# The DRAM scratch of a relative attention, laid out by partition and then by tile

## What was changed

The scratch of a head holds `(partition, tile, column)` instead of `(tile, partition, column)`. The four rows of 2,560 bytes that a partition writes now lie one behind the other, and are written as one run of 10,240 bytes. The read takes the same elements in the same order from their new places: 512 runs of 2,048 bytes. Sizes, buffers, waits and queues are as before.

```diff
-        rows = [scratch[u].rearrange("(t p c) -> p t c", p=P, c=WIN) for u in range(AHEAD)]
-        slanted = [bass.AP(scratch[u].tensor, P - 1, [[WIN - 1, P], [P * WIN, TB], [1, S]]) for u in range(AHEAD)]
+        rows = [scratch[u].rearrange("(p t c) -> p (t c)", p=P, c=WIN) for u in range(AHEAD)]
+        slanted = [bass.AP(scratch[u].tensor, P - 1, [[TB * WIN - 1, P], [WIN, TB], [1, S]]) for u in range(AHEAD)]
...
-                    act.dma_start(rows[g % AHEAD], pc[g % KEPT][:]).then_inc(out_done[g % AHEAD], 16)
+                    act.dma_start(rows[g % AHEAD], pc[g % KEPT][:].rearrange("p t c -> p (t c)")).then_inc(out_done[g % AHEAD], 16)
```

## The program it belongs to

```python
def _relative_shift(x):
    b, h, s, _ = x.shape
    x = jnp.pad(x, ((0, 0), (0, 0), (0, 0), (1, 0)))
    x = x.reshape(b, h, s + 1, s)
    return x[:, :, 1:, :].reshape(b, h, s, s)
...
content_score = jnp.einsum('bhsp,bhtp->bhst', q + u, k)
pos_score = jnp.einsum('bhsp,htp->bhst', q + v, pos)
pos_score = _relative_shift(pos_score)
score = (content_score + pos_score) / jnp.sqrt(jnp.float32(P))
weights = jax.nn.softmax(score, axis=-1)
out = jnp.einsum('bhst,bhtp->bhsp', weights, val)
```

## The kernel as it stood

| what | value |
|---|---|
| time, median of 3 runs | 2863.41 us (2854.82 to 2896.49) |
| the profiled execution's own time | 2845.15 us |
| its span on the slowest core | 2843.3 us (cores: 2811.6 to 2843.3) |
| busy share of the span: TensorE, VectorE, ScalarE, GpSimd | 77%, 67%, 62%, 45% |
| DMA, whole span | 377.42 MB, mean 133 GB/s, 191108 packets |
| DMA, 100 to 300 us | 303 GB/s, engines busy all of the time |
| DMA, 1100 to 1200 us (after the attention) | 14 GB/s, engines busy 10% |
| write of a head, issue to landing, median | 10.3 us |
| read of a head, issue to landing, median | 9.9 us |

### One profiled run, no edit

One profiled execution on the slowest core, in us unless ns is written; L12 is line 12 of the kernel. 1 busy time (PEld: TensorE's weight loads), 2 busy tenths in 40 slices (PEclk: granted clock), 3 DMA queues, 4 the chain that ended last, 5 costly groups with the idle time before them and its releaser, 6 DMA issues. The chain is left out here.

```text
span 2843.3 us, 49684 instructions; the slowest of 8 cores (2811.6 to 2843.3 us)
## 1 busy us (share of the span) xinstructions
PE 2180.5 (77%) x17330; PEld 1265.0 (44%) x17330; DVE 1909.4 (67%) x3203; ACT 1753.0 (62%) x3536; POOL 1289.8 (45%) x837
## 2 busy tenths in 40 slices
PE   3788888788878877577777777695988889798855
PEld 1444444444444432344444444373655546465532
DVE  2667677666767674299999999324856758576641
ACT  2778777777777755466666676333756656465512
POOL 3454454444445313288888888101432425233220
PEclk7899999999999998799999999796999989898966
DMA  4999999999999970111111100202222222213100
GB/s 137 285 315 299 303 316 307 294 308 305 294 301 320 291 242 3 24 25 14 27 13 28 13 13 2 55 18 84 57 81 67 72 68 67 71 48 88 31 6 19
DMA packets 191108, 377.42 MB, mean 133 GB/s; under 512 B 19718, under 2 KB 38028, under 8 KB 188940
## 3 DMA queue, kind: packets, MB, share of 16 engines
q1 hardware_dynamic: 121836, 203.76, 27.0%
q10 hardware_dynamic: 69024, 170.48, 18.1%
HBM read 161.84 MB, written 168.03 MB: 116 GB/s over the span
## 5 line engine op out<-in xcount | busy, mean ns | idle before, releaser
L673 POOL TENSOR_TENSOR l1a_prob<-l1a_ex,l1a_rec 128x1024 f32<-128x1024 f32 x256 | 514.8, 2011 | 104.8 <-ACT l1a_rec L641 103.8
L1079 DVE CUSTOM_DVE_ANT_0 l0a_s<-l0a_cps_psum,l0a_rel 128x512 f32<-128x512 f32 x512 | 350.6, 685 | 284.1 <-PE l0a_cps_psum L945 150.0
L1043 ACT ACTIVATE l0a_pc<-l0a_pps_psum 128x640 f32<-128x640 f32 x512 | 358.3, 700 | 160.2 <-PE l0a_pps_psum L935 159.2
L1036 ACT ACTIVATE l0a_ex<-l0a_s,l0a_ntop 128x512 f32<-128x512 f32 x512 | 365.8, 715 | 93.2 <-DVE l0a_ntop L1079 90.2
L1086 DVE COPY l0a_et<-l0a_tps_psum 128x512 f32<-128x512 f32 x512 | 352.8, 690 | 46.6 <-PE l0a_tps_psum L953 44.1
L633 ACT ACTIVATE l1a_ex<-l1a_s_psum 128x1024 f32<-128x1024 f32 x256 | 262.7, 1027 | 194.6 <-PE l1a_s_psum L567 194.3
L604 DVE TENSOR_REDUCE l1a_top<-l1a_s_psum 128x128 bf16<-128x1024 f32 x256 | 310.4, 1213 | 26.0 <-PE l1a_s_psum L560 26.0
L953 PE MATMUL l0a_tps_psum<-model_ident,l0a_ex 128*128 128x128 f32 x2048 | 318.6, 280 | 3.5 <-DVE l0a_et L1086 2.8
L880 POOL TENSOR_SCALAR l0a_high<-l0a_x,l0a_marks 128x512 f16<-128x512 f32 x96 | 150.0, 1563 | 372.6 <-ACT l0a_x L1010 372.6
L611 DVE TENSOR_REDUCE l1a_total<-l1a_ex 128x128 f32<-128x1024 f32 x256 | 309.0, 1207 | 2.4 <-ACT l1a_ex L633 2.4
L567 PE MATMUL l1a_s_psum<-l1a_top,l1a_minus 128*128 128x512 bf16 x512 | 156.5, 388 | 160.4 <-DVE l1a_top L604 160.4
(11 more groups left out here) (340 smaller groups left out, 4230.6 us busy)
## 6 DMA issues: line engine op xcount, KB each, us to landing
scratch<-l0a_pc ACTq DMA_DIRECT2D x128, 1280.0 KB, 10.3
l0a_rel<-scratch SPq DMA_DIRECT2D x128, 1024.0 KB, 9.9
l2fa_swappedk<-l2fa_rawk SPq DMA_DIRECT2D x192, 64.0 KB, 2.0
l2fa_swappedq<-l2fa_rawq SPq DMA_DIRECT2D x192, 64.0 KB, 2.0
l2f_wqkv<-in_L_ffn_Wqkv SPq DMA_DIRECT2D x6, 1536.0 KB
l2f_vev<-l2fa_v SPq DMA_DIRECT2D x48, 128.0 KB, 2.3
l1f_w<-in_L_ffn_w SPq DMA_DIRECT2D x16, 256.0 KB, 6.4
l2f_wo<-in_L_ffn_Wo SPq DMA_DIRECT2D x6, 512.0 KB
```

Source lines behind the costliest of these rows:

```text
L673: nc.gpsimd.tensor_tensor(prob[n % PROBS][:].rearrange("p b q -> p q b"), ex[n % EXS][:], rec[n % EXS][:].rearrange("p (q b) -> p q b", b= ...
L1036: nc.scalar.activation(ex[g % EXS][t][:], s[t][:], ACT.Exp, scale=-1.0, bias=ntop[:, g % 2, t:t + 1]).then_inc(ex_ready, 1)
L1043: nc.scalar.activation(pc[g % KEPT][:, t, :], p_ps[:, first_col:first_col + WIN], ACT.Copy).then_inc(pc_ready, 1)
L1079: nc.vector.tensor_tensor_reduce(s[t][:], c_ps[t % 2][:], rel[g % RINGS][:, t, :], 1.0, 3.0e38, ALU.add, ALU.min, ntop[:, g % 2, t:t + 1]) ...
```

## A guess before measuring

DMA transfers were taken to set the attention's pace, or stand within 4% of what does. Saving 0.26 us a head, 34 us over 128 heads, partly lost to matmul waits, gave 2,830 us, range 2,755 to 2,885 us.

## Timing with the edit

The kernel now needs 1.0% more time.

The change made the kernel slower: 1.0102 of the time before (95% interval 1.0067 to 1.0138, 20 runs of each kernel). The medians over all runs, 2914.65 us against 2869.71 us, differ by more because they count every run, also those in which the cores of one die had a lower clock; the ratio leaves such runs out. The profiled executions took 2845.15 us before and 2873.32 us after.

What follows compares the result with a forecast made beforehand.

Steps and rivals of the forecast that it cites:

- All of it lies on the path if transfers set the pace: Relative attention: the whole saved engine time, 0.26 us a head, 34 us over 128 heads, would shorten the kernel.
- The saving per packet: Scratch writes: a tenth of 109 ns, 11 ns, is fixed per packet; 384 of 512 such costs go each head.
- The bound on what can come back: Relative attention: at most the score's wait for the read tile, 59.4 us in 77 heads, 99 us over 128.
- The neighbouring addresses: Scratch reads: four runs of one partition side by side in DRAM may help a little, balancing gain lost to matmul waits.
- The way to the other side: Attention transfers: reads at 140 ns, writes gaining nothing, cost 0.45 us a head, 57 us in all; kernel about 2,920 us.

## Review

### Why the prediction was wrong

**What was forecast.** 2,830 us, a gain of about 1.2%, with a chance of 0.08 for a loss of over 2%. Measured was a loss of 1.0% (interval 0.7% to 1.4%). That it lies within 2%, to which 0.58 was given, owes nothing to the mechanism that was forecast.

**The main cause.** With its runs merged, a head's write is served by each DMA engine in one block (in one stretch of 3 us it had 99.6% of the engines' time and a waiting read 1.3%) and takes turns less often with the read in the other queue: at least four of the 16 engines worked for each of the two in 0.18 of the time, not 0.31. So the times from a read's issue to its landing spread, from a standard deviation of 1.49 to one of 2.34 us, and 80 of 864 reads took over 14 us instead of 8. The score of a head waits for its read, and the write and the read of three heads later hang on that score; the waits for late reads rose from 87 to 107 us for a core in 800 us. Behind such waits TensorE's granted clock fell, and it stood at its lower level of 1.2 GHz for 82 us of the 800 instead of 50. Two measurements show that run length beside a second queue is the cause. With the new addresses and the old runs of 2,560 bytes the time was that of before (ratio 1.0000, interval 0.9956 to 1.0044). With both transfers issued from one queue, long and short runs took the same time (0.9876 and 0.9877).

**The step that failed.** The prediction took the saved engine time as a saving of the kernel: "All of it lies on the path if transfers set the pace", and it took DMA engines that are 97 to 99% busy, and a need of 7.5 us in a pace of 7.8 us a head, as a sign that they do. The saving came, but the pace did not follow it: the engines of the changed kernel were busy 94.3% of the time, not 98.5%, and a head took 7.97 us, not 7.70, though its transfers needed 7.43 us of each engine, not 7.54. Nor was 7.70 us all that the engines could do: with the same bytes and runs issued from one queue a head took 7.32 us. What the prediction left out of its sum is the order in which an engine serves two queues, and that a read is issued only 0.02 us after its write has landed, so that the pace also hangs on how evenly the transfers land.

**The saving per packet.** A read packet was priced at 126 ns and a write packet at 109 ns, from 60 us of the trace; over 600 us and eight cores they took 112.2 and 123.5 ns. The two errors cancel in the sum, 235 against 236 ns. The fixed cost of a packet was put at 11 ns, with 0.26 us saved a head. The mean time of 2,560 written bytes fell from 123.5 to 118.1 ns, so four runs cost 22 ns more than one, about 7 ns for each of the three saved. That is 0.17 us a head, or 22 us over 128 heads; the reads gave back 0.06 us of it (112.2 to 114.0 ns). The sign was right and the size too large by a half.

**The bound on what can come back.** The score's wait for the read, 59.4 us in 77 heads, was named as the most that could be won. It moved the other way, to 69.6 us in the same 600 us, in fewer and longer waits (16 of 4.4 us against 24 of 2.5). A total doesn't tell this: what grew is the length of single waits, with 112 of over 4 us on all cores from 100 to 900 us, not 48.

**The neighbouring addresses.** Rows of a partition side by side were expected to help reads a little. They did not measurably, nor did the wider steps in DRAM cost anything: with the new addresses and the old runs the ratio was 1.0000.

**The way to the other side.** As the strongest way to a loss the prediction named that "a run of 10,240 bytes holds an engine four times as long ahead of a waiting read". That was near the right mechanism with the wrong account of it. It was priced as slower read packets, 126 to 140 ns and 57 us in all; the read packets stayed within 2 ns, and the loss was about 29 us, with the DMA engines idle more of the time. It should have been weighed by what it does to the one transfer that is waited for, not by what it adds to the transfers' sum.

**What stays open.** Why the block is what it is was not measured: a head's write of eight, sixteen and 32 runs for an engine took 1.0102, 1.0060 and 1.0000 of the time before, but with the number of runs their bytes changed too (10,240, 5,120 and 2,560). How the loss divides between waits and clock was not separated by a run. In the traces, from 100 to 900 us, a core waited 20 us more for reads and stood 32 us longer at half of its full clock, which is worth at most 16 us (an estimate: half of 32, as if TensorE had been needed all along). 105 of the 113 falls of the clock came right behind a wait of over 2 us for a read, so the clock is more likely an effect of the spread than a cause beside it; no run held it fixed.

### What to carry to other kernels

When two DMA queues share the same engines, the number and length of runs can decide how finely the engines take turns, as they did here, and a transfer that is cheaper by itself can delay the one that somebody waits for; look at the minimum, median and maximum from issue to landing, not at the busy share. Before pricing a change of a transfer, follow what releases its issue: here the list of waits of the issuing queue showed at once that every read hung on its write. If a write and a read alternate anyway, issuing both from one queue fixes their order: here that gave 1.2%, with the writes issued about 1 us earlier as well, and six DRAM scratches in place of five gave 1.0%.

### What the runs showed of the hardware

- One queue for both transfers was not slower than two. With long runs in one queue the DMA engines' share over 300 to 600 us was 1.02 and they moved 327 GB/s on the slowest core, against 0.97 and 303 GB/s with two queues and short runs. The share counts the packets' own times, and these sum to more than 16 engines have, so packets of an engine overlap a little, which is how it can pass 1.
- Long runs save little on writes of this size: 123.5 ns for 2,560 bytes, 239.8 ns for 5,120 and 472.2 ns for 10,240, which is 123.5, 119.9 and 118.1 ns for every 2,560 bytes.
- The harm of a long run lay in what it did to the transfer beside it. Reads of unchanged size and address pattern had a standard deviation from issue to landing of 2.34 us beside long writes in another queue, and of 0.72 us behind the same writes in their own.
- A late transfer can cost more than its wait. After 2.6 us without work TensorE's granted clock stood at 0.52 for the next 7 us, and a matmul of 512 columns took 0.61 us, not 0.38 us.
